# Coarser and fewer semaphore signals between VectorE and TensorE in a graph-network kernel

### Which function is being tuned?

```python
# first network, three times (batch norm and relu after the first two)
h   = jnp.einsum('ni,rio->nro', x, einsum('rb,bio->rio', comp_l, bases_l))
msg = h[src, etype]                                   # 100,000 rows of 128
agg = segment_sum(msg * norm[:, None], dst, num_segments=N)
x   = agg + x @ root_l + bias_l
# second network
h = x @ W_in + b_in
for _ in range(3):
    cur = segment_sum(cur[col] * edge_weight[:, None], row, num_segments=N)
    acc = acc + cur
out = acc / 4 @ W_out + b_out
```

### What does the change do?

The selections of a chunk are signalled once, by the last of them, and TensorE waits once per chunk for them. Before its first product of a block TensorE no longer waits for the copy of the block three before. That product no longer signals; VectorE takes a one-hot buffer as free when the carry, and not the first product, of the block that used it is done.

```diff
-        block_summed, block_carried, block_kept = ...
+        block_carried, block_kept = sem("block_carried"), sem("block_kept")
+        def chunks(k, c=0):
+            return NQ * k + c
...
                 def count_block(m):
                     pe.wait_ge(src_hot_ready, m + 1)
-                    if m >= 3:
-                        pe.wait_ge(block_kept, m - 2)
-                    t.matmul(psum[:, 4 + m % 3, :], dst_hot[:, m % DR, :], src_hot[:, m % SR, :],
-                             start=True, stop=False).then_inc(block_summed, 1)
+                    t.matmul(psum[:, 4 + m % 3, :], dst_hot[:, m % DR, :], src_hot[:, m % SR, :], start=True, stop=False)
...
+                    pe.wait_ge(visit_ready, chunks(k, c + 1))
                     for v in chunk_of(c):
...
-                        pe.wait_ge(visit_ready, n + 1)
                         pe.wait_ge(visit_in[n % MV], visit_loads(k, v))
...
                 if k:
-                    dve.wait_ge(visit_ready, visits(k))
+                    dve.wait_ge(visit_ready, chunks(k))
                 def select(c):
                     for at in chunk_of(c):
...
-                        v.tensor_scalar(to, iota[:, 0:W2], low, norm[...], ALU.is_equal, ALU.mult).then_inc(visit_ready, 1)
+                        last = v.tensor_scalar(to, iota[:, 0:W2], low, norm[...], ALU.is_equal, ALU.mult)
+                    last.then_inc(visit_ready, 1)
                 def spread_sources(c):
                     for m in built(k, c):
                         if m >= SR:
-                            dve.wait_ge(block_summed, m - SR + 1)
+                            dve.wait_ge(block_carried, m - SR + 1)
```

More of the change, by code:

```diff
@@ L324, in build @@
         src_hot_ready = sem("src_hot_ready")
-        block_summed, block_carried, block_kept = sem("block_summed"), sem("block_carried"), sem("block_kept")
+        block_carried, block_kept = sem("block_carried"), sem("block_kept")
         block_stored = [sem(f"block_stored{r}") for r in range(KR)]
@@ L1614, in select @@
                         to, low = visit_sel[:, n % SV, :], visit_dst[:, at:at + 1]
-                        v.tensor_scalar(to, iota[:, 0:W2], low, norm[:, at:at + 1], ALU.is_equal, ALU.mult).then_inc(visit_ready, 1)
+                        last = v.tensor_scalar(to, iota[:, 0:W2], low, norm[:, at:at + 1], ALU.is_equal, ALU.mult)
+                    last.then_inc(visit_ready, 1)
                 def spread_sources(c):
```

### What did one profiled run look like?

One profiled execution on the slowest core, in us unless ns is written; L12 is line 12 of the kernel. 1 busy time (PEld: TensorE's weight loads), 2 busy tenths in 40 slices (PEclk: granted clock), 3 DMA queues, 4 the chain that ended last, 5 costly groups with the idle time before them and its releaser, 6 DMA issues.

```text
span 5354.7 us, 66549 instructions
## 1 busy us (share of the span) xinstructions
PE 3940.1 (74%) x14160; PEld 1992.2 (37%) x14160; DVE 3231.6 (60%) x8826; ACT 1109.8 (21%) x1906; POOL 2710.8 (51%) x2646
## 2 busy tenths in 40 slices
PE   7017676777767777777777867777777669999997
PEld 3013343333333333343333333333333334444443
DVE  6965455444445666666666466666666676455464
ACT  4000000000013333333333433333333340000000
POOL 0666677676652666666666066666666610000000
PEclk9556666656668888989888988898888979999998
DMA  6011111111125444444444534444444438888895
GB/s 230 6 35 45 47 46 46 46 47 46 46 68 192 123 120 122 125 122 125 121 123 125 218 110 124 123 124 124 124 122 122 124 95 300 297 288 296 291 300 164
DMA packets 416155, 716.49 MB, mean 134 GB/s; under 512 B 98515, under 2 KB 322056, under 8 KB 415535
## 3 DMA queue, kind: packets, MB, share of 16 engines
q1 hardware_dynamic: 331562, 544.93, 30.1%
q0 software_dynamic: 84096, 166.09, 12.3%
q10 hardware_dynamic: 130, 1.20, 0.1%
HBM read 431.85 MB, written 279.93 MB: 133 GB/s over the span
## 4 chain that ended last, share of the span: by engine, by line
PE 58%; issue 16%; POOL 8%; DVE 7%; another core or an unknown queue 6%; DMA 3%; ACT 1%; SPq 1%; DVEq 0%; POOLq 0%; ACTq 0%
PE psum L936 20%; PE psum L923 11%; PE psum L984 7%; PE psum L985 7%; PE psum L912 6%; POOL area L604 6%; PE psum L883 3%; POOL key_list L574 3%; DMA area<-msg_table,visit_src 2%; PE psum L898 1%; DVE agg_and L1645 1%; DVE edge_area L1163 1%; DVE area L1615 1%; PE psum L999 1%
## 5 line engine op out<-in xcount | busy, mean ns | idle before, releaser
L604 POOL DMA_INDIRECT area<-msg_table,visit_src x2490 | 2530.2, 1016 | 1419.0 <-issue 600.7
L936 PE MATMUL psum<-area 128*128 128x256 f32 x4980 | 1904.9, 483 | 341.0 <-DMA area<-msg_table,visit_src 127.3
L936 PEld LDWEIGHTS psum<-area 128*128 128x128 f32 x4980 | 1023.8, 234 | 861.3 <-issue 566.9
L1645 DVE TENSOR_TENSOR agg_and<-agg_and,psum 128x256 f32 x1245 | 522.3, 420 | 1204.9 <-PE psum L936 539.8
L654 ACT CAST bufE<-psum 128x512 f16<-128x512 f32 x1507 | 883.3, 586 | 1666.5 <-PE psum L923 796.6
L923 PE MATMUL psum<-bufE,carry 128*128 128x512 f16 x1506 | 634.3, 421 | 677.4 <-issue 503.4
L1615 DVE TENSOR_SCALAR area<-iota,agg_and 128x256 f32<-128x256 f32 x2490 | 884.4, 417 | 14.2 <-ACT agg_and L670 12.6
L984 PE MATMUL psum<-area,edge_area 128*128 128x512 f16 (+1 forms) x1911 | 691.1, 369 | 16.2 <-DMA area<-counts 9.0
L985 PE MATMUL psum<-area,edge_area 128*128 128x512 f16 (+1 forms) x1911 | 690.6, 369 | 0.0
L923 PEld LDWEIGHTS psum<-bufE,carry 128*128 x1506 | 148.0, 98 | 1324.6 <-issue 1308.9
L912 PE MATMUL psum<-bufE 128*128 128x512 f16 x1507 | 627.1, 416 | 2.0 <-remote 0.7
(11 more groups left out here) (326 smaller groups left out, 1904.2 us busy)
## 6 DMA issues: line engine op xcount, KB each, us to landing
area<-counts SPq DMA_DIRECT2D x252, 896.0 KB, 4.5
counts<-bufE SPq DMA_DIRECT2D x1507, 128.0 KB
msg_table<-area SPq DMA_DIRECT2D x147, 512.0 KB, 2.6
area<-msg_table,visit_src POOLq DMA_INDIRECT x2490
agg_and<-counts SPq DMA_DIRECT2D x162, 128.0 KB, 4.5
area<-counts SPq DMA_DIRECT2D x21, 224.0 KB, 3.3
bufE<-inv_sqrt SPq DMA_DIRECT2D x2, 1568.0 KB, 11.3
out<-cur SPq DMA_DIRECT2D x12, 256.0 KB
```

Of the source, the lines that this page charges most:

```text
L604: g.indirect_dma_start(out=msg[:, n % MV, :], out_offset=None, in_=msg_table, in_offset=bass.IndirectOffsetOnAxis(ap=visit_src[:, v:v + 1] ...
L936: t.matmul(psum[:, banks[c % len(banks)], at:at + W2], msg[:, n % MV, :], visit_sel[:, n % SV, :], start=v % 2 == 0, stop=v % 2 == 1).then ...
L1645: v.tensor_tensor(to, to, psum[:, banks[c % len(banks)], at:at + W2], ALU.add).then_inc(visit_added, 1)
```

### How long did it take before?

| | |
|---|---|
| time, median of 3 runs | 5408.81 us (5401.2 to 5417.69) |
| profiled execution, its own time | 5356.81 us |
| its span | 5354.7 us |
| TensorE matmul, busy | 3940.1 us (74%) |
| VectorE, busy | 3231.6 us (60%) |
| GpSimd, busy | 2710.8 us (51%) |
| ScalarE, busy | 1109.8 us (21%) |
| chain that ended last: TensorE / issue / GpSimd / VectorE | 58% / 16% / 8% / 7% |
| visits of layer 0 alone (450 to 1450 us): granted clock | 0.62 |
| visits and blocks of layer 1 (1800 to 2900 us): granted clock | 0.88 |

### Did it help?

The kernel needs nearly the same time, 0.24% less.

The change takes 5386.51 us (median of 20 runs, 5376.28 to 5407.17) against 5401.1 us of the kernel before in the same rounds (20 runs, 5385.24 to 5417.69): a ratio of 0.9976, 95% interval 0.9965 to 0.9987. It is faster by a quarter of a per cent: 13 us by the ratio, 14.6 us by the two medians. The forecast was 5,407 us and no change; the time lies in its range, but a small gain is there.

The account below looks back on a forecast made before the run. The prediction took the carry-to-carry ring to bind where blocks are built and GpSimd's gather issue to pace layer 0. A 0 to 10 us gain and a 5 to 10 us loss cancel: 5,407 us, range 5,378 to 5,436 us.

Parts of the forecast that it names:

- no change: Whole kernel: gain and loss cancel, time within 0.3% of the kernel before, chance 0.5.
- The ring from one block's carry by way of ScalarE's copy to the next carry: Where blocks are built: carry, ScalarE's copy, next carry bind at 1.14 us a block, and the change keeps this whole.
- The dropped wait for the copy of three blocks before: Block building: never the last wait to end; costs at most a slot in TensorE's sequencer, which is hidden.
- freeing the one-hot buffers behind the carry: Block building: VectorE's buffers come free about half a microsecond later, spent out of slack as VectorE runs some three chunks ahead.
- Layers 1 and 2 gain 0 to 10 us from fewer instructions in TensorE's queue: Layers 1 and 2: fewer sequencer instructions gain 0 to 10 us.
- One signal per chunk costs 5 to 10 us in layer 0: Layer 0: waiting for four selections adds some 1 us per late chunk; mostly hidden by GpSimd's pace, 5 to 10 us left.
- 92 waits of TensorE for VectorE's selections: Layer 0: TensorE's waits for selections, 106 us in 1,000, taken as the count of late chunks.
- The far side: Layer 0: every late chunk fills GpSimd's buffers, about 95 us on the path, 5,504 us; slower by over 0.3% had chance 0.23.
- the loss that was to cancel the gain: Layer 0: 5 to 10 us lost to chunk-wise signals, set against 0 to 10 us gained in layers 1 and 2.

### Why was the prediction partly right?

In each of three layers TensorE makes 830 visits (the product of 128 gathered rows with a selection matrix that VectorE writes), in chunks of four; in layers 1 and 2 it also builds 1,507 blocks of the count matrix between them. The change made the kernel faster by 0.24% (5386.51 against 5401.1 us, interval of the ratio 0.9965 to 0.9987; measured again in other rounds, 0.9980). Its main cause is that TensorE executes 3,370 fewer waits of its own, and it pays in the two layers with blocks, where 2,748 of them stood. With those waits put back, all of them already met and every signal as in the change, the ratio to the kernel before was 1.0016 (1.0005 to 1.0028): the gain is gone. Put back in layer 0 alone they cost nothing that can be seen (0.9979, interval 0.9968 to 0.9990).

*The ring from one block's carry by way of ScalarE's copy to the next carry sets the pace where blocks are built, and the change leaves it whole: right for a steady stretch, and not the whole pace.* There it took 1.14 us before and 1.13 us after. But only 640 of the 1,505 stretches from carry to carry were that short (under 1.16 us) before, and 690 after; the rest were longer.

*The dropped wait for the copy of three blocks before is worth nothing, and freeing the one-hot buffers behind the carry is paid out of slack: not decided.* With these two alone the kernel took 5357.32 us against 5358.6 us, ratio 1.0000 (0.9988 to 1.0013). VectorE did come to wait more often for a block (94 times in 1,200 us by the trace, 58 before), and TensorE did not wait for its selections in layer 1. But a gain and a loss can cancel in this ratio, and the traces hint at such a loss: the end of layer 0, from TensorE's last weight load for a visit to the aggregation of the batch norm, took 12.9 and 14.8 us in the two kernels without this part and 22.7 to 29.1 us in the eight with it.

*Layers 1 and 2 gain 0 to 10 us from fewer instructions in TensorE's queue: the mechanism was right, and the term too small.* The net gain is 13 us in the first rounds and 11 us in the second (5415.53 less 5404.98). From the ratio with all waits put back, 1.0016, to that of the change, 0.9976 or 0.9980, it is 19 to 21 us, an estimate, as the two were not timed on one chip. How much of it the waits at the visits carry is open: with them alone put back the ratio was 0.9992 (0.9983 to 1.0001), which overlaps with that of the change. A wait of its own takes about 0.1 us in TensorE's queue: the visit's weight load came 0.13 us behind the carry's with it and 0.03 us without. In a steady stretch that is covered, for the visit's product started 0.21 us behind the carry's either way; so the cost per wait on the path is far below 0.1 us. The Trainium skill (Advanced Engine Details and Errata, Network/Comms) gives 50 to 100 ns for reading a semaphore's value from a sequencer. The 0.1 us of this trace lies at its upper end; that such a reading is all that a met wait costs, no run shows.

*One signal per chunk costs 5 to 10 us in layer 0, so that gain and loss cancel: this is the step that failed.* The prediction took 92 waits of TensorE for VectorE's selections and charged each late chunk about 1 us, most of it hidden. The 92 are waits by name, not chunks: by the trace of the kernel before, 45 of 208 chunks started right behind a selection. The delay itself came: a late chunk started 1.1 us after its first selection was done with one signal per chunk and 0.1 us after with single signals, on average. But nothing of it that can be measured was left on the path. With layer 0 put back to single signals, the rest as in the change, the kernel took 5405.34 us and with the full change 5404.98 us, and the visits of layer 0 took 1,199.6 and 1,199.8 us in the two traces. The likely reason is argued and not measured by itself: GpSimd's gathers mostly set the pace in layer 0 (0.95 us each and 0.30 us between them), and a TensorE that starts a chunk 1 us late makes it up before the 16 message buffers are full. Without that term the forecast would have been a gain of some microseconds.

*The far side, every late chunk on the path and 5,504 us, did not come.*

That the time lies in the forecast range is in part luck: the loss that was to cancel the gain didn't come, and the gain was just too small to pass the 0.3% (16 us) that the forecast drew as the border of "no change".

What stays open: in which of the longer stretches of layers 1 and 2 a single wait shows on the path; the gain is the size of one trace's scatter, so the traces can't say. Why the kernel with all waits put back was slower than the one before (1.0016, some 8 us), with as many instructions, is open too. The 8 to 10 us by which the end of layer 0 is longer in its trace would be enough, and would also hide a gain of the blocks' dropped waits in the ratio of 1.0000; this fits, but rests on one trace of each kernel. The signals of layers 1 and 2 could cost as much, and no run took them apart.

### What carries over to other kernels?

A wait that is always met is not free: it takes a place in its engine's queue. Here it mattered in the layers where TensorE goes from one short product to the next, and not where it waits for data anyway, as in layer 0 and in the steady ring. Before charging a coarser signal with a delay, look for what sets the pace of that stage: here some 1 us in 58 of 208 chunks was made up. Gains near 0.2% need many runs on one chip; here two medians of the same kernel on different chips lay 1.1% apart (5358.6 and 5415.53 us).

### What was not expected of the hardware?

The cost of waits grew faster than their number. The 3,370 instructions that the change drops are worth some 11 to 13 us net, 3 to 4 ns each over the whole kernel, and 19 to 21 us, about 6 ns each, by the run that puts them all back. With 6,740 more than in that run, the kernel took 189.41 us longer (5555.29 less 5365.88), 28 ns each. The traces show where: a 512-column product of 0.21 us covers one such instruction in the queue behind it, while with three in front of a visit its product started 0.34 us behind the carry's. Where the carry waited for ScalarE's copy that was still hidden (1.13 us from carry to carry with six waits too). But over layers 1 and 2 the median from carry to carry rose from 1.30 to 1.49 us, and TensorE's named waits for the copy shrank from 152.6 to 5.7 us: in the longer stretches TensorE hardly waited for the copy any more, so the copy hid little of the queue.
